# Convolution stage of a conditioned FFN kernel: products taken sum by sum round six banks, all input sums on GpSimd, LoRA products of two samples in column halves

## The chip, the cores and the metric

The kernel runs on one core of a Trainium2 chip. The metric is the device time in microseconds (us) of one execution. Before the change the median of three runs is 2779.08 us (2778.58 to 2780.98). All operands are fp32; the program is one launch with three stages after a prologue: convolution, projection, attention-like lookup.

## The reference

For each of 32 samples (`x` is 32 x 128 channels x 2048) two layers are added to `x`. Only the first half of the first one is touched here:

```python
out = lax.conv_general_dilated(x, weight, window_strides=(1,), padding=[(4, 4)],
                               feature_group_count=4)          # 9 taps, 128 -> 128 channels
out = out + (c @ c_weight.T)[:, :, None] + bias[None, :, None]  # the context row of a sample
# then the FFN of layer 0, on out.reshape(8, 1024, 2048):
base = x @ kernel + bias                                        # the projection stage
Ax   = einsum('bri,bti->btr', A_eff, x_flat)                    # LoRA products, r = 32
Ax_s = einsum('ri,bti->btr', lora_A_shared, x_flat)             # shared LoRA products, r = 32
```

`A_eff` is one 32 x 2048 matrix for each group of four samples. The convolution stage writes the convolved sample (`scr_ct`) and both LoRA products of it (`scr_ax`, 64 x 128) to HBM; the projection stage reads them back.

## The kernel before, in words

The function `convolve` runs five engine programs side by side, joined by semaphores; nothing is planned, the order is the order in which the code is written.

The 2048 positions of a sample are folded into 4 phases, so the convolution becomes products with 128 x 128 weights (`taps`), for 4 channel groups. Two neighbouring outputs share work: four input sums or differences `ein[0..3]` (128 x 1024 each, made of shifted views `tap(n, k)` of the sample buffer `xb`) are multiplied with four combined tap matrices. For one sample that gives 4 sums (`k`) x 2 output halves (`jc`) = 8 groups of 4 products; a group fills one PSUM bank (128 x 512). An fp32 product of the program is two matmul records in the trace (1024 products, 2048 records at line 452).

- **TensorE** (`group`, line 452) takes the sums in the order 1, 2, 0, 3, first all four for output half 0, then for half 1, and counts finished groups in `conv_mm`. Between them stand the LoRA products of the sample before (`adapter`, line 461): 16 products with a 128 x 64 weight (`la`), accumulated in rows 0 to 63 of bank 6 or 7, in two blocks of 8. TensorE works on 6 banks by the table `banks`; two banks are used twice in a sample.
- **VectorE** makes one of the four input sums (`inputs`, line 511), and takes the banks out: `centre` (531) adds the context row, `sides` (538, 539) makes even and odd outputs, `even` (545) and `odd` (551) add the last two banks. That is 10 steps of 128 x 512 a sample, counted in `conv_out`. In every odd sample it also makes `klo` (564), the low part of a kernel slice for the projection.
- **GpSimd** makes the other three differences (435, 438, 441), each after TensorE has read the old content of that `ein` buffer, counted in `e_pool`. It also issues the loads of the kernel slices `kraw` (425) and of `la` (431).
- **SyncE** loads `xb` (75) for sample n once the sums of sample n - 2 are made, and the context rows `crow` (71).
- **ScalarE** makes `khi` (595), stores each finished sample `ct` (597), copies the LoRA products out of PSUM (600) and stores them (602).

`ct`, `la`, `xb`, `crow` have two buffers each, `ein` one for each sum. TensorE and VectorE run 8 samples written out and then loops of 8.

Of the kernel before, what the change touches and what calls it, by code (L numbers as in the profile page):

```python
# [357 lines left out]
def convolve(nc, ps, a, scr, khi, klo, kraw, taps, xb, crow, done_sems):  # L358
# [5 lines left out]
    BODY = 2 * SPB  # L364
    AHEAD = SPB
    GROUPS_MM, STEPS_OUT = 8, 10
    banks = (0, 1, 2, 3), (4, 5, 0, 2)
    with ExitStack() as ctx:
        at = Places(nc, ctx, "conv")
        ct = [at.sb(f"ct{i}", [P, KC, C]) for i in range(2)]  # L370
        la = [at.sb(f"la{i}", [P, KC, 2 * R]) for i in range(2)]
        axs = [at.sb(f"axs{i}", [2 * R, P]) for i in range(2)]
# [8 lines left out]
        la_in = [at.sem(f"la_in{i}") for i in range(2)]  # L381

        e_dve, e_pool = at.sem("e_dve"), at.sem("e_pool")
# [6 lines left out]
        ct_st = [at.sem(f"ct_st{i}") for i in range(2)]  # L390
# [3 lines left out]
        def tap(u, k):  # L394

            return xb[u % 2][:, :, k:k + M - 1:2]

        @block.sync
        def _(sp):
            for n in range(2, N):  # L400
# [6 lines left out]
                load_ctx(sp, scr, crow, crow_in, n, n % 2)  # L407
            for i in range(2):
                sp.wait_ge(ct_st[i], 16 + 16 * N // 2)
                sp.wait_ge(ax_st[i], 16 + 16 * N // 2)  # L410

        @block.gpsimd
        def _(pool):
            kern = kernel_chunks(a, 0)
            pool.sem_clear(done_sems)
            for i in range(2):
                pool.sem_inc(x_in[i], 16)
                pool.sem_inc(crow_in[i], 16)
            for n in range(N):
                if n % 2 == 0:  # L420
                    kc = n // 2

                    if kc >= 2:
                        pool.wait_ge(k_lo, kc - 1)
                    pool.dma_start(kraw[:, kc, :], kern[kc // QC, kc % QC]).then_inc(k_in[kc % 2], 16)
                if n % SPB == 0:
                    b = n // SPB

                    if b >= 2:
                        pool.wait_ge(ax_mm, SPB * (b - 1) + AHEAD)  # L430
                    pool.dma_start(la[b % 2][:, :, :], scr["la"][b]).then_inc(la_in[b % 2], 16)
                pool.wait_ge(x_in[n % 2], 16 * (n // 2 + 1))
                if n:
                    pool.wait_ge(conv_mm, GROUPS_MM * (n - 1) + 6)
                pool.tensor_tensor(ein[2][:, :, :], tap(n, 2), tap(n, 1), ALU.subtract).then_inc(e_pool, 1)
                if n:
                    pool.wait_ge(conv_mm, GROUPS_MM * (n - 1) + 7)
                pool.tensor_tensor(ein[0][:, :, :], tap(n, 0), tap(n, 2), ALU.subtract).then_inc(e_pool, 1)
                if n:
                    pool.wait_ge(conv_mm, GROUPS_MM * (n - 1) + 8)  # L440
                pool.tensor_tensor(ein[3][:, :, :], tap(n, 1), tap(n, 3), ALU.subtract).then_inc(e_pool, 1)

        @block.tensor
        def _(pe):
            pe.sem_inc(ax_mm, AHEAD)

            def group(u, k, jc):

                bank = ps[banks[jc][k]]
# [6 lines left out]
            def adapter(n, i, u, first):  # L456

                if first and u % SPB == 0:
                    pe.wait_ge(la_in[u // SPB], 16 * (i + 1))
                for kc in range(0 if first else QC, QC if first else KC):  # L460
                    mm = pe.matmul(ps[6 + u % 2][0:2 * R, 0:P], la[u // SPB][:, kc, :], ct[u % 2][:, kc, :],  # L461
                                   start=(kc == 0), stop=(kc == KC - 1))
                if not first:
                    mm.then_inc(ax_mm, 1)

            def sample(i, u, start=False):
                n = BODY * i + u
                done, now = STEPS_OUT * n, STEPS_OUT * (n + 1)
                ahead = (n - 1, i, u - 1) if u else (n - 1, i - 1, BODY - 1)

                pe.wait_ge(e_dve, n + 1)
                pe.wait_ge(conv_out, done + 9)
                group(u, 0, 0)
                pe.wait_ge(e_pool, 3 * n + 1)
                group(u, 1, 0)
                pe.wait_ge(e_pool, 3 * n + 2)
                pe.wait_ge(conv_out, done + 10)
                group(u, 2, 0)

                if not start:  # L480
                    pe.wait_ge(ax_out, n)
                    adapter(*ahead, True)
                pe.wait_ge(e_pool, 3 * n + 3)
                group(u, 3, 0)
                group(u, 0, 1)
                group(u, 1, 1)
                pe.wait_ge(conv_out, now + 1)
                group(u, 2, 1)
                if not start:
                    adapter(*ahead, False)  # L490
                pe.wait_ge(conv_out, now + 4)
                group(u, 3, 1)

            for u in range(BODY):
                sample(0, u, start=(u == 0))
            with pe.Fori(1, N // BODY) as i:
                for u in range(BODY):
                    sample(i, u)
            pe.wait_ge(conv_out, STEPS_OUT * (N + 1))
            pe.wait_ge(ax_out, N)  # L500
            adapter(N - 1, N // BODY - 1, BODY - 1, True)
            adapter(N - 1, N // BODY - 1, BODY - 1, False)

        @block.vector
        def _(dve):
            dve.sem_inc(conv_out, STEPS_OUT)

            def inputs(t2, u):

                dve.wait_ge(x_in[u % 2], 16 * (t2 + 1))  # L510
                dve.tensor_tensor(ein[1][:, :, :], tap(u, 1), tap(u, 2), ALU.add).then_inc(e_dve, 1)  # L511

            def sample(i, u, last=False):
                n = BODY * i + u
                t2 = BODY // 2 * i + u // 2
                mm, out = GROUPS_MM * n, STEPS_OUT * (n + 1)

                def spread(jc, par):
                    rows = ct[u % 2][:, QC * jc + PH * par:QC * jc + PH * (par + 1), :]
                    return rows.rearrange("p q (g o) -> p g q o", g=GROUPS)  # L520
# [4 lines left out]
                row = crow[u % 2][:, :].rearrange("p (g o) -> p g o", g=GROUPS)  # L525
                row = row.unsqueeze(2).to_broadcast([P, GROUPS, PH, GC])

                def centre(jc):

                    dve.wait_ge(conv_mm, mm + 4 * jc + 1)  # L530
                    dve.tensor_tensor(wide(vt[jc]), wide(ps[banks[jc][0]]), row, ALU.add).then_inc(conv_out, 1)

                def sides(jc):

                    dve.wait_ge(conv_out, out + 5 * jc + 1)
                    dve.wait_ge(conv_mm, mm + 4 * jc + 2)
                    side = wide(ps[banks[jc][1]])
# [3 lines left out]
                def even(jc):  # L541

                    dve.wait_ge(conv_out, out + 5 * jc + 2)
                    dve.wait_ge(conv_mm, mm + 4 * jc + 3)
                    dve.tensor_tensor(spread(jc, 0), spread(jc, 0), wide(ps[banks[jc][2]]), ALU.add).then_inc(conv_out, 1)

                def odd(jc):

                    dve.wait_ge(conv_out, out + 5 * jc + 3)
                    dve.wait_ge(conv_mm, mm + 4 * jc + 4)  # L550
                    dve.tensor_tensor(spread(jc, 1), spread(jc, 1), wide(ps[banks[jc][3]]),  # L551
                                      ALU.subtract).then_inc(conv_out, 1)

                dve.wait_ge(crow_in[u % 2], 16 * (t2 + 1))
                centre(0)

                dve.wait_ge(ax_mm, n - 1 + AHEAD)
                dve.wait_ge(ct_st[u % 2], 16 * (t2 + 1))
                sides(0)
                even(0)  # L560
                if u % 2:
                    kc = BODY // 2 * i + u // 2
# [13 lines left out]
            inputs(0, 0)  # L576
            with dve.Fori(0, N // BODY - 1) as i:
                for u in range(BODY):
                    sample(i, u)
            for u in range(BODY):  # L580
# [1035 lines left out]
```

## Time and profile before

| | |
|---|---|
| median of 3 runs | 2779.08 us |
| profiled execution: its own time / its span | 2777.03 / 2775.3 us |
| TensorE busy over the span | 2680.1 us, 97% |
| first to last matmul of the convolution stage | 120.16 to 488.78 us |
| one sample in that stage, steady | 11.32 us |
| first matmul of the projection | 497.88 us |

Times in the trace count from the span's start. "PE" is TensorE's matmul, "PEld" its weight load, which overlaps it, DVE is VectorE, ACT ScalarE, POOL GpSimd, SP SyncE. Matmuls are pipelined: a record lasts longer than the distance to the next one, so busy time of a group of records is counted once where they overlap. L452 is line 452 of the kernel above. "SPq" and "ACTq" rows are issues of DMAs.

### The profile page before, as it was taken

Reading aid. Unit: us, or ns where it says so; the run is one execution under the profiler, and the core shown is the slowest. Engines: PE = TensorE matmul, PEld = TensorE weight load, DVE = VectorE, ACT = ScalarE, POOL = GpSimd, SP = SyncE. Lnnn points to the kernel's source line nnn. Section 1 sums busy time; section 2 is a strip of 40 time slices with the busy share of each in tenths; the row PEclk is TensorE's granted clock in tenths of the full one; section 3 lists DMA queues with packets and bytes.
Section 4 is the critical chain, followed back from the end, with each engine's and each line's share of the span. In section 5 each row is a group of like instructions: output and inputs, shape, how many; then the busy total and the mean of one; then the engine's idle time right before and its main releaser. Section 6 shows DMA issues by size and latency. Waiting matters only on the chain. (4 is left out here: it accounts for less than half of the span.)

```text
span 2775.3 us, 40168 instructions
## 1 busy us (share of the span) xinstructions
PE 2680.1 (97%) x14804; PEld 2290.2 (83%) x14804; DVE 1394.7 (50%) x2528; ACT 676.2 (24%) x1187; POOL 282.0 (10%) x256
## 2 busy tenths in 40 slices
PE   6599999899999999999999999999997999999998
PEld 4499999788888888887888888888887999999997
DVE  2377776233433334345443333333336676676766
ACT  0000000122222222223222222222223444444443
POOL 0155655000000000001000000000001000000000
PEclk9799999999999999999999999999999999999999
DMA  7666665432333333335333233333344443434443
GB/s 221 209 227 236 227 230 182 136 111 105 126 119 124 107 117 119 112 127 216 120 127 126 103 116 117 124 119 111 118 140 175 156 162 138 166 149 166 151 150 123
DMA packets 131148, 409.88 MB, mean 148 GB/s; under 512 B 28536, under 2 KB 51584, under 8 KB 105328
## 3 DMA queue, kind: packets, MB, share of 16 engines
q1 hardware_dynamic: 85136, 201.45, 21.8%
q10 hardware_dynamic: 30528, 137.38, 12.1%
q0 software_dynamic: 15424, 70.22, 7.6%
q8 instruction: 40, 0.66, 0.1%
q14 instruction: 20, 0.16, 0.0%
HBM read 264.95 MB, written 144.05 MB: 147 GB/s over the span
## 5 line engine op out<-in xcount | busy, mean ns | idle before, releaser
L1002 PE MATMUL bank<-khi,proj_chi 128*128 128x512 f32 x2048 | 812.3, 397 | 13.6 <-DVE proj_clo L821 13.6
L1002 PE MATMUL bank<-klo,proj_chi 128*128 128x512 f32 x2048 | 806.4, 394 | 0.0
L1002 PE MATMUL bank<-khi,proj_clo 128*128 128x512 f32 x2048 | 647.1, 397 | 0.0
L821 DVE TENSOR_TENSOR proj_clo<-raw,proj_chi 128x512 fp32r<-128x512 f32 x256 | 176.3, 689 | 604.7 <-ACT proj_chi L805 603.0
L1002 PEld LDWEIGHTS bank<-khi,proj_chi 128*128 128x128 f32 x2048 | 385.5, 188 | 105.2 <-issue 13.7
L1002 PEld LDWEIGHTS bank<-klo,proj_chi 128*128 128x128 f32 x2048 | 385.5, 188 | 95.2
L1002 PEld LDWEIGHTS bank<-khi,proj_clo 128*128 128x128 f32 x2048 | 385.4, 188 | 94.6
L805 ACT ACTIVATE proj_chi<-raw 128x512 fp32r<-128x512 f32 x256 | 161.3, 632 | 1087.3 <-PE bank L1002 758.9
L452 PE MATMUL bank<-taps,conv_e 128*128 128x128 f32 x2048 | 248.5, 280 | 7.5 <-DVE conv_e L511 4.8
L452 PEld LDWEIGHTS bank<-taps,conv_e 128*128 128x128 f32 x2048 | 235.9, 193 | 18.9 <-issue 11.9
L1168 PE MATMUL bank<-wh,zh 128*128 128x288 f32 x1024 | 227.2, 303 | 0.6 <-DVE zl L1363 0.6
L1168 PE MATMUL bank<-wh,zl 128*128 128x288 f32 x1024 | 219.9, 296 | 0.0
L1168 PE MATMUL bank<-wl,zh 128*128 128x288 f32 x1024 | 219.4, 296 | 0.0
L847 DVE TENSOR_TENSOR proj_yo<-bank,proj_yo 128x512 f32<-128x512 f32 x128 | 82.4, 686 | 212.3 <-PE bank L1002 206.9
L1168 PEld LDWEIGHTS bank<-wh,zh 128*128 128x128 f32 x1024 | 165.4, 190 | 3.6 <-DVE zl L1363 1.0
L1168 PEld LDWEIGHTS bank<-wh,zl 128*128 128x128 f32 x1024 | 165.1, 189 | 0.0
L1168 PEld LDWEIGHTS bank<-wl,zh 128*128 128x128 f32 x1024 | 164.7, 189 | 0.0
L740 POOL DMA_DIRECT2D proj_braw<-scr_lb x32 | 15.8, 495 | 1447.7 <-PE bank L1014 1447.4
L1271 ACT ACTIVATE zh<-bank 128x512 fp32r<-128x512 f32 x128 | 76.4, 597 | 261.4 <-PE bank L1155 260.9
L1363 DVE TENSOR_TENSOR zl<-bank,zh 128x512 fp32r<-128x512 f32 x128 | 88.1, 688 | 94.7 <-ACT zh L1271 93.0
L461 PE MATMUL bank<-conv_ct,conv_la 128*64 128x128 f32 x1024 | 125.3, 276 | 0.8 <-DVE conv_ct L551 0.8
L461 PEld LDWEIGHTS bank<-conv_ct,conv_la 128*64 128x64 f32 x1024 | 110.1, 137 | 8.5 <-DVE conv_ct L551 1.0
(196 smaller groups left out, 2933.3 us busy)
## 6 DMA issues: line engine op xcount, KB each, us to landing
raw<-scr_ct SPq DMA_DIRECT2D x64, 1024.0 KB, 5.0
xb<-in_xph SPq DMA_DIRECT2D x32, 1024.0 KB, 8.2
scr_ct<-conv_ct ACTq DMA_DIRECT2D x32, 1024.0 KB, 5.3
proj_yo<-in_x SPq DMA_DIRECT2D x64, 512.0 KB, 3.6
scr_z<-proj_zo ACTq DMA_DIRECT2D x64, 512.0 KB, 2.7
scr_yz<-proj_yo ACTq DMA_DIRECT2D x64, 512.0 KB, 2.6
raw<-scr_z SPq DMA_DIRECT2D x32, 1024.0 KB, 4.8
att_yz<-scr_yz POOLq DMA_DIRECT2D x32, 1024.0 KB, 5.1
```

The costliest lines, as they stand in the source:

```text
L452: mm = pe.matmul(bank[:, g * P:(g + 1) * P], lhs[:, g, P * jc:P * (jc + 1)], taps[:, tap_of, g, :], start=True, stop=True)
L461: mm = pe.matmul(ps[6 + u % 2][0:2 * R, 0:P], la[u // SPB][:, kc, :], ct[u % 2][:, kc, :], start=(kc == 0), stop=(kc == KC - 1))
L740: pool.dma_start(braw[i * AR:i * AR + R, :], scr["lb"][b][:, cols]).then_inc(b_in, 16)
L805: act.activation(chi[:, QK * j:QK * (j + 1), :], craw[u % 2][:, QK * j:QK * (j + 1), :], ACT.Copy).then_inc(c_hi, 1)
L821: dve.tensor_tensor(clo[:, s, :], craw[u % 2][:, s, :], chi[:, s, :].bitcast(F32), ALU.subtract).then_inc(c_lo, 1)
L847: add = dve.tensor_tensor(yo[u % 2][:, s], ps[2 * (u % 2) + h][:, :], yo[u % 2][:, s], ALU.add)
L1002: mm = pe.matmul(out[h][:, :], lhs[:, kc, :], rhs[:, kc, h * BANK:(h + 1) * BANK], start=(kc == 0 and lhs is chi and rhs is khi), stop=(kc ...
L1168: mm = pe.matmul(u_ps[h][:, 0:HW], lhs[:, k, :], w[:, k, h * HW:(h + 1) * HW], start=(k == 0 and lhs is zh and w is wh), stop=(k == KC - 1 ...
L1271: act.activation(zh[:, T4 * j:T4 * (j + 1), :], t_ps[j % 2][:, :].rearrange("p (k c) -> p k c", c=P), ACT.Copy).then_inc(z_hi, 1)
L1363: dve.tensor_tensor(zl[:, s, :], t_ps[j % 2][:, :].rearrange("p (k c) -> p k c", c=P), zh[:, s, :].bitcast(F32), ALU.subtract).then_inc(z_ ...
```

## The change

The stage's five programs are rewritten, prologue and later stages stay as they are. In words:

- TensorE takes each sum for both output halves in turn, so one `ein` buffer is free after two groups. Group number i (8 in a sample) uses bank i mod 6, and waits for the VectorE step that took out group i - 6 (`freed`).
- All four input sums are on GpSimd, in the order in which TensorE wants them. VectorE's add (line 511) is gone, with its semaphore `e_dve`.
- The loads of `kraw` and `la` are issued by SyncE, between the loads of `xb` and `crow`. `la` has one buffer, and is reloaded after the pair that read it last.
- LoRA products are taken for two samples at a time, in every even sample from the third on: for each of 16 slices one product of the first sample into rows 0 to 63 of the bank, and one of the second into rows 64 to 127. `ct` has three buffers for that. One copy and one store serve the pair.
- VectorE takes the banks out in the same order: both centres, both sides, both evens, (klo), both odds.
- All 32 samples are written out; there are no loops and no register arithmetic left in this stage.

```diff
-    banks = (0, 1, 2, 3), (4, 5, 0, 2)
+    CT = 3
+    RING = 6
+    def bank_of(n, k, jc):
+        return ps[(GROUPS_MM * n + JC * k + jc) % RING]
+    def freed(n, k, jc):
+        i = GROUPS_MM * n + JC * k + jc - RING
+        return STEPS_OUT * (i // GROUPS_MM) + (1, 2, 4, 6, 7, 8, 9, 10)[i % GROUPS_MM] if i >= 0 else 0
...
         @block.sync
+            load_k(0)
+            sp.dma_start(la[:, :, :], scr["la"][0]).then_inc(la_in, 16)
             for n in range(2, N):
-                sp.wait_ge(e_dve, n - 1)
-                sp.wait_ge(e_pool, 3 * (n - 1))
+                sp.wait_ge(e_pool, 4 * (n - 1))
                 load_x(sp, a, xb, x_in, n, n % 2)
-                sp.wait_ge(conv_out, STEPS_OUT * n)
+                sp.wait_ge(conv_out, STEPS_OUT * (n - 1))
                 load_ctx(sp, scr, crow, crow_in, n, n % 2)
+                if n % 2 == 0:
+                    load_k(n // 2)
+                if n % SPB == 2 and n > SPB:
+                    sp.wait_ge(ax_mm, SPB // 2 * (n // SPB))
+                    sp.dma_start(la[:, :, :], scr["la"][n // SPB]).then_inc(la_in, 16)
...
         @block.gpsimd
             for n in range(N):
+                if n >= 2:
+                    pool.wait_ge(x_in[n % 2], 16 * (n // 2))
+                for pos, (i, lhs, op, rhs) in enumerate(((1, 1, ALU.add, 2), (2, 2, ALU.subtract, 1),
+                                                         (0, 0, ALU.subtract, 2), (3, 1, ALU.subtract, 3))):
+                    if n:
+                        pool.wait_ge(conv_mm, GROUPS_MM * (n - 1) + 2 * (pos + 1))
+                    pool.tensor_tensor(ein[i][:, :, :], tap(n, lhs), tap(n, rhs), op).then_inc(e_pool, 1)
...
         @block.tensor
+            def adapter(pair, jc):
+                if jc == 0:
+                    pe.wait_ge(conv_out, STEPS_OUT * (2 * pair + 2))
+                    pe.wait_ge(la_in, 16 * (pair // 2 + 1))
+                    if pair >= 2:
+                        pe.wait_ge(ax_out, pair - 1)
+                for kc in range(QC * jc, QC * (jc + 1)):
+                    for v in range(2):
+                        mm = pe.matmul(ps[6 + pair % 2][2 * R * v:2 * R * (v + 1), 0:P], la[:, kc, :],
+                                       ct[(2 * pair + v) % CT][:, kc, :], start=(kc == 0), stop=(kc == KC - 1))
+                if jc:
                     mm.then_inc(ax_mm, 1)
...
+            for n in range(N):
+                pair = n // 2 - 1 if n and n % 2 == 0 else None
+                pe.wait_ge(e_pool, 4 * n + 1)
+                group(n, 0, 0)
+                group(n, 0, 1)
+                pe.wait_ge(e_pool, 4 * n + 2)
+                group(n, 1, 0)
+                group(n, 1, 1)
+                if pair is not None:
+                    adapter(pair, 0)
+                pe.wait_ge(e_pool, 4 * n + 3)
+                group(n, 2, 0)
+                group(n, 2, 1)
+                if pair is not None:
+                    adapter(pair, 1)
+                pe.wait_ge(e_pool, 4 * n + 4)
+                group(n, 3, 0)
+                group(n, 3, 1)
+            for jc in range(JC):
+                adapter(N // 2 - 1, jc)
...
         @block.vector
                 centre(0)
+                centre(1)
+                if n >= CT:
+                    dve.wait_ge(ax_mm, (n - CT) // 2 + 1)
+                    dve.wait_ge(ct_st[n % CT], 16 * (n // CT))
                 sides(0)
+                sides(1)
                 even(0)
+                even(1)
...
                 odd(0)
-                centre(1)
-                if not last:
-                    dve.wait_ge(conv_mm, mm + 5)
-                    inputs(BODY // 2 * i + (u + 1) // 2, u + 1)
-                sides(1)
-                even(1)
                 odd(1)
```

TensorE, one sample of before in the steady part (names: `conv_e1` is `ein[1]`, `conv_la1` and `conv_ct1` are buffer 1 of `la` and `ct`; x4 are the four products of a group, x8 a block of LoRA products):

```order
L452 MATMUL bank0<-taps,conv_e1 128x128 x4
L452 MATMUL bank1<-taps,conv_e2 128x128 x4
L452 MATMUL bank2<-taps,conv_e0 128x128 x4
L461 MATMUL bank7<-conv_ct1,conv_la1 64x128 x8
L452 MATMUL bank3<-taps,conv_e3 128x128 x4
L452 MATMUL bank4<-taps,conv_e1 128x128 x4
L452 MATMUL bank5<-taps,conv_e2 128x128 x4
L452 MATMUL bank0<-taps,conv_e0 128x128 x4
L461 MATMUL bank7<-conv_ct1,conv_la1 64x128 x8
L452 MATMUL bank2<-taps,conv_e3 128x128 x4
```

TensorE of the changed kernel, from the last sum of an odd sample to the first two LoRA products in the even one after it:

```order
L460 MATMUL bank0<-taps,conv_e3 128x128 x4
L460 MATMUL bank1<-taps,conv_e3 128x128 x4
L460 MATMUL bank2<-taps,conv_e1 128x128 x4
L460 MATMUL bank3<-taps,conv_e1 128x128 x4
L460 MATMUL bank4<-taps,conv_e2 128x128 x4
L460 MATMUL bank5<-taps,conv_e2 128x128 x4
L473 MATMUL bank7<-conv_ct2,conv_la 64x128
L473 MATMUL bank7<-conv_ct0,conv_la 64x128
```

A sum now stands twice in a row, and the LoRA products of two samples alternate: the last two rows go on in turn to 16 products (8 of each sample), which is a block; odd samples have none. Over a pair of samples there are two blocks of 16 instead of four of 8.

GpSimd of before, from the issue of a `kraw` and an `la` load over two samples' first sums:

```order
L425 DMA kraw<-in_kernel 128x1024 [waits conv_k_lo]
L431 DMA conv_la<-scr_la 128x1024
L435 TENSOR_TENSOR conv_e<-xb 128x1024 [waits conv_conv_mm,conv_x_in0]
L438 TENSOR_TENSOR conv_e<-xb 128x1024 [waits conv_conv_mm]
L441 TENSOR_TENSOR conv_e<-xb 128x1024 [waits conv_conv_mm]
L435 TENSOR_TENSOR conv_e<-xb 128x1024 [waits conv_conv_mm,conv_x_in1]
```

SyncE of the changed kernel, two samples of the steady part:

```order
L75 DMA xb<-in_xph 128x4x512 [waits conv_e_pool]
L71 DMA crow<-scr_crow 128x128 [waits conv_conv_out]
L75 DMA xb<-in_xph 128x4x512 [waits conv_e_pool]
L71 DMA crow<-scr_crow 128x128 [waits conv_conv_out]
L415 DMA kraw<-in_kernel 128x1024 [waits conv_k_lo]
L431 DMA conv_la<-scr_la 128x1024 [waits conv_ax_mm]
L75 DMA xb<-in_xph 128x4x512 [waits conv_e_pool]
```

Both loads moved from GpSimd's queue into SyncE's, ahead of the `xb` load of every odd sample; GpSimd has only the four sums of a sample left.

## Rows read from the trace of the kernel before

**Rows 1.** The page's busy times: us, share of the span, instructions.
```profile
PE 2680.1 (97%) x14804; PEld 2290.2 (83%) x14804; DVE 1394.7 (50%) x2528; ACT 676.2 (24%) x1187; POOL 282.0 (10%) x256
```

**Rows 2.** Windows (stretch, length, busy us by engine, granted clock, DMA share, GB/s).
```profile
300.00:400.00 100.00, 100.00 (x850) 94.79 (x849) 70.90 (x102) 6.67 (x13) 59.08 (x33) 1.00 0.65 235
92.00:100.00 8.00, 7.97 (x25) 2.08 (x26) 4.12 (x7) 0.00 (x0) 0.00 (x0) 0.71 1.03 415
```

**Rows 3.** Waits from 130 to 485 us: who for whom, us, times, longest.
```profile
PE bank L452 <- DVE conv_ct L545: 1.1, 1, 1.1
POOL conv_e L435 <- PE bank L452: 142.5, 31, 5.4
```

**Rows 4.** Timeline of a steady sample: start, us, instruction, count, wait before it.
```profile
300.74 0.68 DVE L539 TENSOR_TENSOR conv_ct<-conv_vt,bank 128x512 f32<-128x512 f32 x1
301.33 0.68 DVE L545 TENSOR_TENSOR conv_ct<-conv_ct,bank 128x512 f32<-128x512 f32 x1
...
301.97 3.84 PE L452 MATMUL bank<-taps,conv_e 128*128 128x128 f32 x32
...
305.74 1.96 PE L461 MATMUL bank<-conv_ct,conv_la 128*64 128x128 f32 x16
...
307.63 3.84 PE L452 MATMUL bank<-taps,conv_e 128*128 128x128 f32 x32
...
310.72 2.57 POOL L435 TENSOR_TENSOR conv_e<-xb 128x1024 f32<-128x1024 f32 x1 [5.03 <-PE bank L452]
```

**Rows 5.** Timeline of TensorE in the prologue, 97.9 to 115.4 us, and clock there.
```profile
97.93 1.94 PE L270 MATMUL bank<-pro_loraB,pro_G 128*64 128x512 f32 x8
99.80 1.06 PE L277 MATMUL bank<-pro_keysT,pro_wrT 64*48 64x512 f32 x2
100.78 14.56 PE L281 MATMUL bank<-pro_wvd,pro_avT 128*128 128x128 f32 x128
97.90:100.80 2.90, 2.90 (x13) 0.58 (x11) 2.07 (x3) 0.00 (x0) 0.00 (x0) 1.00 1.07 390
```

**Rows 6.** Groups by line, 130 to 485 us: busy us, mean ns, idle before.
```profile
L452 PEld LDWEIGHTS bank<-taps,conv_e 128*128 128x128 f32 x2001 | 228.2, 192 | 11.9 <-issue 11.9
L461 PE MATMUL bank<-conv_ct,conv_la 128*64 128x128 f32 x992 | 121.6, 276 | 0.0
L461 PEld LDWEIGHTS bank<-conv_ct,conv_la 128*64 128x64 f32 x992 | 106.6, 137 | 7.5
L438 POOL TENSOR_TENSOR conv_e<-xb 128x1024 f32<-128x1024 f32 x31 | 58.7, 1892 | 0.0
L564 DVE TENSOR_TENSOR klo<-kraw,khi x12 | 14.6, 1217 | 0.0
```

**Rows 7.** The `xb` load: its line, and its time from issue to landing.
```profile
L75 SPq DMA_DIRECT2D xb<-in_xph x32: 550/551/630, 74.3 to 452.9; - x32
DMA to landing us min/median/max: 5.4/8.2/11.1
```

**Rows 8.** Timeline at the stage's start, and a window of it.
```profile
118.88 1.23 DVE L511 TENSOR_TENSOR conv_e<-xb 128x1024 f32<-128x1024 f32 x1 [0.55 <-POOLq L415]
120.16 1.70 PE L452 MATMUL bank<-taps,conv_e 128*128 128x128 f32 x8 [4.82 <-DVE conv_e L511]
123.44 8.56 PE L452 MATMUL bank<-taps,conv_e 128*128 128x128 f32 x56 [1.58 <-POOL conv_e L435]
133.12 2.92 PE L452 MATMUL bank<-taps,conv_e 128*128 128x128 f32 x24 [1.12 <-DVE conv_ct L545]
123.40:127.40 4.00, 3.96 (x17) 3.82 (x18) 1.28 (x2) 1.06 (x1) 3.69 (x2) 0.50 0.31 128
```

**Rows 9.** Timeline at the stage's end.
```profile
483.06 1.16 PE L452 MATMUL bank<-taps,conv_e 128*128 128x128 f32 x8
484.33 0.69 DVE L551 TENSOR_TENSOR conv_ct<-conv_ct,bank 128x512 f32<-128x512 f32 x1 [1.99 <-PE bank L452]
485.07 3.71 PE L461 MATMUL bank<-conv_ct,conv_la 128*64 128x128 f32 x32 [0.85 <-DVE conv_ct L551]
```

More of the change, by code:

```diff
@@ L380, in convolve @@
         crow_in = [at.sem(f"crow_in{i}") for i in range(2)]
-        la_in = [at.sem(f"la_in{i}") for i in range(2)]
-        e_dve, e_pool = at.sem("e_dve"), at.sem("e_pool")
+        la_in = at.sem("la_in")
+        e_pool = at.sem("e_pool")
         conv_mm = at.sem("conv_mm")
@@ L388, in convolve, with tap, load_k @@
         ax_out = at.sem("ax_out")
-        ct_st = [at.sem(f"ct_st{i}") for i in range(2)]
+        ct_st = [at.sem(f"ct_st{i}") for i in range(CT)]
         ax_st = [at.sem(f"ax_st{i}") for i in range(2)]
         block = ctx.enter_context(nc.Block())
-        def tap(u, k):
-            return xb[u % 2][:, :, k:k + M - 1:2]
+        def tap(n, k):
+            return xb[n % 2][:, :, k:k + M - 1:2]
         @block.sync
         def _(sp):
+            kern = kernel_chunks(a, 0)
+            def load_k(kc):
+                if kc >= 2:
+                    sp.wait_ge(k_lo, kc - 1)
+                sp.dma_start(kraw[:, kc, :], kern[kc // QC, kc % QC]).then_inc(k_in[kc % 2], 16)
+            load_k(0)
+            sp.dma_start(la[:, :, :], scr["la"][0]).then_inc(la_in, 16)
@@ L408, in _ @@
+            for i in range(CT):
+                sp.wait_ge(ct_st[i], 16 * len(range(i, N, CT)))
             for i in range(2):
-                sp.wait_ge(ct_st[i], 16 + 16 * N // 2)
-                sp.wait_ge(ax_st[i], 16 + 16 * N // 2)
+                sp.wait_ge(ax_st[i], 16 * N // 4)
         @block.gpsimd
         def _(pool):
-            kern = kernel_chunks(a, 0)
             pool.sem_clear(done_sems)
-            for i in range(2):
-                pool.sem_inc(x_in[i], 16)
-                pool.sem_inc(crow_in[i], 16)
@@ L419, in _ @@
             for n in range(N):
[L420 to L440, printed above, removed]
@@ L443, in _, with group @@
         @block.tensor
         def _(pe):
-            pe.sem_inc(ax_mm, AHEAD)
-            def group(u, k, jc):
-                bank = ps[banks[jc][k]]
+            def group(n, k, jc):
+                bank = bank_of(n, k, jc)
+                if freed(n, k, jc):
+                    pe.wait_ge(conv_out, freed(n, k, jc))
                 lhs, tap_of = ((ein[1], 1), (ein[2], 3), (ein[0], 0), (ein[3], 2))[k]
@@ L454, in group @@
                 mm.then_inc(conv_mm, 1)
[L456 to L463, printed above, removed]
-                    mm.then_inc(ax_mm, 1)
@@ L466, in sample @@
[L466 to L502, printed above, removed]
+            def adapter(pair, jc):
[9 more added lines that the diff above has]
+                if jc:
+                    mm.then_inc(ax_mm, 1)
@@ L504, in _, with sample @@
+            for jc in range(JC):
+                adapter(N // 2 - 1, jc)
         @block.vector
         def _(dve):
[L506 to L516, printed above, removed]
+            def sample(n):
+                mm, out = GROUPS_MM * n, STEPS_OUT * n
@@ L518, in spread @@
                 def spread(jc, par):
-                    rows = ct[u % 2][:, QC * jc + PH * par:QC * jc + PH * (par + 1), :]
+                    rows = ct[n % CT][:, QC * jc + PH * par:QC * jc + PH * (par + 1), :]
                     return rows.rearrange("p q (g o) -> p g q o", g=GROUPS)
@@ L523, in wide @@
                     return t[:, :].rearrange("p (g q o) -> p g q o", g=GROUPS, q=PH)
-                row = crow[u % 2][:, :].rearrange("p (g o) -> p g o", g=GROUPS)
+                row = crow[n % 2][:, :].rearrange("p (g o) -> p g o", g=GROUPS)
                 row = row.unsqueeze(2).to_broadcast([P, GROUPS, PH, GC])
                 def centre(jc):
-                    dve.wait_ge(conv_mm, mm + 4 * jc + 1)
-                    dve.tensor_tensor(wide(vt[jc]), wide(ps[banks[jc][0]]), row, ALU.add).then_inc(conv_out, 1)
+                    dve.wait_ge(conv_mm, mm + 1 + jc)
+                    dve.tensor_tensor(wide(vt[jc]), wide(bank_of(n, 0, jc)), row, ALU.add).then_inc(conv_out, 1)
                 def sides(jc):
-                    dve.wait_ge(conv_out, out + 5 * jc + 1)
-                    dve.wait_ge(conv_mm, mm + 4 * jc + 2)
-                    side = wide(ps[banks[jc][1]])
+                    dve.wait_ge(conv_out, out + 1 + jc)
+                    dve.wait_ge(conv_mm, mm + 3 + jc)
+                    side = wide(bank_of(n, 1, jc))
                     dve.tensor_tensor(spread(jc, 0), wide(vt[jc]), side, ALU.add).then_inc(conv_out, 1)
@@ L566, in sample @@
                 odd(0)
-                centre(1)
-                if not last:
-                    dve.wait_ge(conv_mm, mm + 5)
-                    inputs(BODY // 2 * i + (u + 1) // 2, u + 1)
-                sides(1)
-                even(1)
-                odd(1)
[L576 to L580, printed above, removed]
-                sample(N // BODY - 1, u, last=(u == BODY - 1))
+                odd(1)
@@ L583, in _ @@
+            for n in range(N):
+                sample(n)
         @block.scalar
         def _(act):
[L585 to L602 removed]
@@ L604, in _, with adapter @@
-            with act.Fori(0, N // 4) as i:
-                for u in range(4):
-                    sample(i, u)
+            pairs = scr["ax"].rearrange("(t w) r p -> t (w r) p", w=2)
+            def adapter(pair):
+                act.wait_ge(ax_mm, pair + 1)
+                if pair >= 2:
+                    act.wait_ge(ax_st[pair % 2], 16 * (pair // 2))
+                act.activation(axs[pair % 2][:, :], ps[6 + pair % 2][:, 0:P], ACT.Copy).then_inc(ax_out, 1)
+                act.wait_ge(ax_out, pair + 1)
+                act.dma_start(pairs[pair], axs[pair % 2][:, :]).then_inc(ax_st[pair % 2], 16)
@@ new lines, in _ @@
+            for n in range(N):
+                if n % 2 == 0:
+                    kc = n // 2
+                    act.wait_ge(k_in[kc % 2], 16 * (kc // 2 + 1))
+                    act.activation(khi[:, kc, :], kraw[:, kc, :], ACT.Copy).then_inc(k_hi, 1)
+                    if n:
+                        adapter(n // 2 - 1)
+                act.wait_ge(conv_out, STEPS_OUT * (n + 1))
+                act.dma_start(scr["ct"][n], ct[n % CT][:, :, :].rearrange("p k c -> p (k c)")).then_inc(ct_st[n % CT], 16)
```

48 lines of the change are left out of this document (15 added, 33 removed).

## The prediction

> **What bounds the kernel now.** I read the page's busy times first: TensorE is busy for 97% of the span [rows 1], so the question for any stage is whether it computes there or only looks busy while it waits. The window of the steady convolution, 300 to 400 us, answers for this stage: TensorE 100 of 100 us at clock 1.00, VectorE 71, GpSimd 59, DMA share 0.65 [rows 2]. The waits from 130 to 485 us agree: TensorE waited once, for 1.1 us; GpSimd waited 142.5 us for TensorE [rows 3]. So the stage's time is the number of matmul records times their distance, and the timeline gives that distance: a block of 32 convolution records starts at 301.97, the block of 16 LoRA records after it at 305.74, the next convolution block at 307.63 [rows 4]. Half a sample is 5.66 us, a sample 11.32, a pair of samples 22.64. What changes no record's distance and adds no wait to TensorE is worth nothing here.
>
> **Distances.** 128 records of the same 128x128 shape take 14.56 us without a break [rows 5]. The last one counts with its full 0.28 us [rows 6], so one is (14.56 - 0.28) / 127 = 0.112 us. LoRA records alone: 32 in 3.71 us [rows 9], (3.71 - 0.28) / 31 = 0.110. Half a sample is then 32 x 0.112 + 16 x 0.110 = 5.34, and the missing 0.32 us is the change of shape, there and back, once for each LoRA block.
>
> **The LoRA pairs** are the large term. Before, a pair of samples has four blocks of 16 records: 4 x (1.76 + 0.32) = 8.32 us. After, it has two blocks of 32 records, in which products for rows 0 to 63 and 64 to 127 alternate. What that is worth depends on whether two halves run at once. The trace has this form in the prologue: line 270 writes two row halves of one bank with 128x64 weights. Eight of its records, 512 columns each, take 1.94 us at clock 1.00; right after, two records of 512 columns in a single file take 1.06 us [rows 5]. Eight in a file would take some 3.9 us (1.06 less a last record of about 0.59 is 0.47 for each step; 7 x 0.47 + 0.59). They took half of that, so two run at once. Bounds for a block of 32 records: in pairs 16 x 0.110 + 0.32 = 2.08 us, in a file 32 x 0.110 + 0.32 = 3.84 us. I take 2.08, the end where the row of the same form lies; with 128 columns that row has no likeness, which is why the other end stays in the range. A pair of samples becomes 2 x 64 x 0.112 + 2 x 2.08 = 14.34 + 4.16 = 18.50 us, 4.14 less than 22.64.
>
> The Trainium skill speaks against this: "TensorE: Matmul & The Clock Gate", Part 3, says that a weight load overlaps running matmuls only when its row group differs, and both halves here use all rows. By it the loads would stand between the pairs. This case's trace disagrees for one width: convolution weights load for 192 ns each, all rows, while records follow at 0.112 us [rows 6, 5]. By the trace the block stays at 2.08 and the sum below at 2711; by the rule it would be 2781, the fifth rival.
>
> **Do the others keep up at 18.50 a pair?** An odd sample now has no LoRA block and lasts 64 x 0.112 = 7.17 us, an even one 11.33.
>
> GpSimd: four sums of 1.89 us [rows 6], 7.57 a sample, 15.1 a pair. The add is not shown on GpSimd; below is VectorE's 1.23 for it [rows 8], above the 2.57 of line 435 [rows 4], and I take the 1.89 of the two subtractions. Line 435 is the one that lies beside VectorE's add from SBUF to SBUF; that add goes, and of this kind only klo stays, once a pair, so I add 0.7: 15.8 of 18.5. It fits in time as well: the sum for the next sample may start once TensorE has read the old one, a quarter of a sample in, and is wanted only when that sample begins its quarter, 7 us or more after that.
>
> VectorE: ten steps a sample. In a row they start 0.60 us apart [rows 4], 0.69 with a wait; with klo 1.22 [rows 6] a pair takes 13 to 15 us. It is tight in the odd sample: the first side step starts when group 2 is out, about 2.9 us in, then six steps (3.6), klo (1.15), two steps (1.3): done at 8.9 us, 1.7 after TensorE's end. The next bank that TensorE needs by then (six groups back) was taken out at 4.1, and the LoRA block that waits for the whole sample stands 3.6 us into the next one. Covered, by 1.8 us.
>
> DMA: the same bytes in 18.5 / 22.64 of the time, so share 0.65 becomes 0.79 and 235 GB/s 288; the chip moved 415 at a share of 1.03 [rows 2]. Moving the loads costs more thought: SyncE runs its issues in order, so `xb` of an odd sample now queues behind 0.5 MB of `kraw` and, every fourth sample, 0.5 MB of `la`. Issued about 2.1 us into the sample two before, it must land 16.5 us in. Landing took 5.4 to 11.1 us with those loads beside it on the other queue [rows 7], so it lands at 13.2 or before; 3 us are left. The waits SyncE meets on the way (VectorE's sample done, the LoRA pair done) end before its `xb` wait does. ScalarE makes half as many LoRA copies; it was idle most of the time.
>
> **Start and end.** GpSimd makes the first sum in 1.90 instead of 1.23 us [rows 8]: +0.5, as a wait of 0.55 goes. In sample 0 TensorE ran at half clock until about 127.4, with a stall for GpSimd before, and sample 1 began at 133.12, 13.0 us after the first record [rows 8]. Now the sums arrive every 1.9 us, faster than 16 records at half clock (17 records in 4.0 us [rows 8], about 3.5), so 32 records run until 127.4 and 32 at 0.112 after it: 10.4 us. At the end, before: last convolution record over at 484.22, VectorE's last step at 485.02, 32 LoRA records until 488.78 [rows 9]. After: VectorE ends 1.7 us later than TensorE, then 64 records in pairs, 3.7.
>
> **Sum.** Before, 120.16 to 488.78: 368.6 us. After: 0.5 + 10.4 + 31 x 7.17 (222.3) + 15 pairs x 4.16 (62.4) + 1.7 + 3.7 = 301.0. The stage is 67.6 shorter. What follows starts on the stage's end and is unchanged. The profiled execution took 2777.0, so 2709.4; the median of the runs is 2.1 above it: 2711.5, and I say 2711.
>
> **Rivals.**
> 1. Two halves run at once, but a pair takes longer than a single record, half-way to the file: the block is 16 x 0.165 + 0.32 = 2.96, 0.88 x 32 blocks = +28: 2739. For it: no row here has fp32 records of 128 columns closer than 0.110, and line 270 had four times the time for each load and issue. Against: its pairs show no loss at all.
> 2. They don't overlap, and the change does not do what it says: 3.84 a block, +56: 2768. Still 11 better than before, since half of the shape changes are gone. Against: rows 5.
> 3. GpSimd becomes the bound: all sums at the 2.57 of line 435, 20.6 a pair, 2.1 x 15.5 = +33: 2744. Against: lines 438 and 441 ran beside VectorE's steps from PSUM at 1.89.
> 4. `xb` lands late behind the queue: from 16.5 us on, each us more costs 16 pairs one us; at 18 us +24: 2735. Against: 11.1 is the most so far.
> 5. A weight load of 137 ns [rows 6] stands open ahead of each pair: 16 x 0.247 + 0.32 = 4.27 a block, +70: 2781, no change.
> 6. Slower: each change of the half is charged like a change of shape, 0.16 us one way: 32 x 0.110 + 0.32 + 16 x 0.16 = 6.4 a block, +138: 2849. It decides from 0.02 us for one change on, where a block costs the 4.2 of two old ones. For it: before, a LoRA block always stayed in one half. Against: at 0.16 each, line 270's eight records, which change halves too, could not end in 1.94.
>
> **Chances.** Forecast 0.66 (own range 2703 to 2722: sample 0 at full clock is 3 less, short waits some more), rival 1 0.10, 2 0.07, 3 0.06, 4 0.04, 5 0.02, 6 0.05. The range 2703 to 2745 leaves out rivals 2, 5 and 6, and some of the forecast's edges. Faster by over 0.2% (5.6 us, about what a measurement tells from none) are the forecast and rivals 1 to 4: 0.93; 0.02 within; 0.05 slower.
>
> **What would show it.** Right: convolution records at 0.112 us without waits; a block of 32 LoRA records over in about 2.1 us, with two starting together; even samples of 11.3 and odd ones of 7.2 us; TensorE at 100% in the stage, last LoRA record near 421 us; DMA share near 0.8. Wrong: a LoRA block of 3 us or more (rivals 1, 2, 5, 6 by its length), GpSimd without idle time and TensorE waiting for `conv_e` (3), or GpSimd waiting for `xb` (4).

## The result and the profile after

The changed kernel takes 2711.74 us (median of 4 runs, 2709.07 to 2713.07); the kernel before, on the same chip, 2779.51 (2778.58 to 2780.98). The ratio is 0.9755, 95% interval 0.9739 to 0.977. Forecast were 2711 us in a range of 2703 to 2745.

The profile of the changed kernel shows an execution of 2713.07 us with a span of 2711.4. First the page's busy times (us, share of the span, instructions):

```profile
PE 2614.3 (96%) x14804; PEld 2233.7 (82%) x14804; DVE 1370.0 (51%) x2496; ACT 671.6 (25%) x1171; POOL 322.7 (12%) x264
```

TensorE has as many records as before [rows 1] and is busy 65.8 us less. Nothing was left out: the same records stand closer together. The window of the steady convolution (columns as in [rows 2]) says the same:

```profile
300.00:400.00 100.00, 100.00 (x1030) 97.08 (x1030) 80.61 (x115) 6.68 (x10) 87.14 (x45) 1.00 0.74 280
```

The 100 us hold 1030 records, where it was 850 [rows 2]; TensorE is busy for all of the window in both, at clock 1.00, so busy time alone doesn't tell them apart. The others came up: VectorE from 71 to 81 us, GpSimd from 59 to 87, the DMA share from 0.65 to 0.74.

The timeline of TensorE over one pair of samples (start, us, instruction, count) is the view that decides between the forecast and its rivals:

```profile
297.25 12.77 PE L460 MATMUL bank<-taps,conv_e 128*128 128x128 f32 x112
309.95 1.97 PE L473 MATMUL bank<-conv_ct,conv_la 128*64 128x128 f32 x32
311.85 2.05 PE L460 MATMUL bank<-taps,conv_e 128*128 128x128 f32 x16
313.83 1.97 PE L473 MATMUL bank<-conv_ct,conv_la 128*64 128x128 f32 x32
315.73 2.50 PE L460 MATMUL bank<-taps,conv_e 128*128 128x128 f32 x20
```

From the convolution records behind one pair's second block to those behind the next pair's is the period: 297.25 to 315.73, 18.48 us. A LoRA block of 32 records takes 1.97 us, as long as the block of 16 did [rows 4]: two halves run at once, with no loss that shows. No row here has a wait in brackets. The waits from 130 to 425 us (engine, line, whom it waited for: us, times, longest) have those of TensorE and GpSimd as follows:

```profile
POOL conv_e L448 <- PE bank L460: 20.9, 16, 2.0
POOL conv_e L448 <- DMA xb<-in_xph: 17.0, 12, 2.8
...
PE bank L473 <- DVE conv_ct L540: 1.7, 1, 1.7
```

In this stretch TensorE waits once, at the stage's end, for VectorE's last step. GpSimd, which waited 142.5 us for TensorE [rows 3], has 20.9 of this wait left, and 17.0 for `xb`. It is close to being needed all the time, but TensorE never waits for it here.

The timeline of the stage's start and of its last LoRA products gives its length:

```profile
120.70 23.29 POOL L448 TENSOR_TENSOR conv_e<-xb 128x1024 f32<-128x1024 f32 x12 [112.16 <-POOLq L85]
122.64 21.07 PE L460 MATMUL bank<-taps,conv_e 128*128 128x128 f32 x160 [5.89 <-POOL conv_e L448]
...
419.05 3.71 PE L473 MATMUL bank<-conv_ct,conv_la 128*64 128x128 f32 x64 [1.73 <-DVE conv_ct L540]
```

The stage lasts from 122.64 to 422.76 (419.05 + 3.71), 300.1 us where it was 368.6 [rows 8, 9]: 68.5 shorter. The span is only 63.9 shorter. In this execution the prologue was over 1.4 us later, and the first sum, now on GpSimd, cost another 1.1. A further 2.3 us went behind the stage's end: 0.8 in the projection, 1.0 in TensorE's wait ahead of the projection's last products, and 0.5 in the third stage. The wait, before and after:

```profile
2093.91 0.77 PE L983 MATMUL bank<-proj_yh,proj_agh 128*128 128x512 f32 x1 [4.72 <-DVE proj_yl L864]
```

```profile
2029.53 0.77 PE L965 MATMUL bank<-proj_yh,proj_agh 128*128 128x512 f32 x1 [5.76 <-DVE proj_yl L846]
```

The traces of the changed kernel and of the nine experiments agree on this: in all ten the prologue is over at 116.2 to 117.5 us, where it was 115.3 before, and this wait is 5.6 to 6.1 us. Neither piece of the program was edited. There is one trace of the kernel before, so whether the change or chance brings this stays open. This execution is also the longest of the four, 1.3 us over their median.

### The profile page after: what moved, and what is told of

Read it like the earlier page. It is cut to its first block and busy times, and to the rows that moved or that the text cites. A ratio compares the mean times of both kernels' runs of the same rounds, so it can differ in the third digit from the quotient of the medians.

```text
span 2711.4 us, 39495 instructions
## 1 busy us (share of the span) xinstructions
PE 2614.3 (96%) x14804; PEld 2233.7 (82%) x14804; DVE 1370.0 (51%) x2496; ACT 671.6 (25%) x1171; POOL 322.7 (12%) x264
## 5 line engine op out<-in xcount | busy, mean ns | idle before, releaser
L448 POOL TENSOR_TENSOR conv_e<-xb 128x1024 f32<-128x1024 f32 x128 | 253.4, 2012 | 150.2 <-POOLq L85 112.2
L460 PE MATMUL bank<-taps,conv_e 128*128 128x128 f32 x2048 | 239.8, 279 | 5.9 <-POOL conv_e L448 5.9
L722 POOL DMA_DIRECT2D proj_braw<-scr_lb x32 | 15.8, 492 | 1448.1 <-PE bank L996 1448.1
L1422 DVE SCALAR_TENSOR_TENSOR att_yz<-bank,att_g,att_yz 128x512 f32<-128x512 f32 x128 | 90.1, 744 | 3.5 <-PE bank L1201 2.5
```

Source lines behind the costliest of these rows:

```text
L448: pool.tensor_tensor(ein[i][:, :, :], tap(n, lhs), tap(n, rhs), op).then_inc(e_pool, 1)
L1422: dve.scalar_tensor_tensor(out=yz[u][:, s], in0=o_ps[h % 2][:, :], scalar=g[11][:, 0:1], in1=yz[u][:, s], op0=ALU.mult, op1=ALU.add).then_ ...
```

## The experiments

All but the diffs below is the changed kernel. Medians are compared with its 2711.74 us; ratios are to the kernel before, with 95% intervals. The kernel before ran beside each experiment and took 2778.8 to 2779.7 us, so a difference of about 1 us between medians says nothing. A `...` in a diff stands for lines left out.

**The concurrency by itself.** Both products of a pair go to rows 0 to 63, the second sample's to the next bank; ScalarE copies twice.

```diff
-                        mm = pe.matmul(ps[6 + pair % 2][2 * R * v:2 * R * (v + 1), 0:P], la[:, kc, :],
+                        mm = pe.matmul(ps[6 + v][0:2 * R, 0:P], la[:, kc, :],
...
```

> The changed kernel, but both LoRA products of a pair go to rows 0 to 63, the first sample's to bank 6 and the second's to bank 7 (two copies instead of one). Theory (the gain is that two column halves run at once): a block of 32 LoRA records takes 32 x 0.109 + 0.34 = 3.8 us instead of 2.1, 32 blocks cost +56 us, so about 2768 us (2762 to 2773); what is left against before, some 11 us, are the shape changes that the pairing saves and the start. Rival (the gain comes from the new order of the sums and from GpSimd): it stays below 2725.

Measured: 2768.64 us (2766.75 to 2770.28), ratio 0.9956 (0.994 to 0.9973). Its timeline, and its group of all LoRA records from 130 to 470 us (columns as in [rows 6]):

```profile
302.75 3.71 PE L473 MATMUL bank<-conv_ct,conv_la 128*64 128x128 f32 x32
```

```profile
L473 PE MATMUL bank<-conv_ct,conv_la 128*64 128x128 f32 x960 | 111.2, 274 | 0.0
```

The same group of the changed kernel, from 130 to 418 us:

```profile
L473 PE MATMUL bank<-conv_ct,conv_la 128*64 128x128 f32 x960 | 59.0, 276 | 0.0
```

A single record lasts as long in both (274 and 276 ns); 960 of them cover 111.2 us in a single file and 59.0 in pairs. So 57 of the 68 us are column halves that run at once. The other 11 are the rest of the change (two blocks for four, the order of the sums, the start), which no run here takes apart.

**The same products, one half after the other.** Rows 0 to 63 and 64 to 127 as before, but all eight products of one sample first.

```diff
-                for kc in range(QC * jc, QC * (jc + 1)):
-                    for v in range(2):
+                for v in range(2):
+                    for kc in range(QC * jc, QC * (jc + 1)):
```

> The changed kernel with both halves, but in a block first the 8 products of the first sample, then the 8 of the second, not in alternation. Theory (TensorE starts matmuls in the order of the program, so two halves overlap only where neighbours in the stream differ): only the border overlaps, a block takes about 3.7 us, about 2765 us (2758 to 2770). Rival (it looks far enough ahead to pair them): 2712 as now.

Measured: 2753.8 us (2753.56 to 2755.67), ratio 0.9905 (0.9888 to 0.9922): a miss, below the range.

```profile
312.18 3.33 PE L473 MATMUL bank<-conv_ct,conv_la 128*64 128x128 f32 x32
```

A block takes 3.33 us, between 1.97 for alternating halves and 3.71 for a single file. The saving of 0.38 is about 3.5 records of 0.110 [rows 9]: the second half begins before the first has ended, but only by a few records. The concurrency therefore depends on the order of the instructions, not on the halves alone.

**The add back on VectorE.** The first input sum is made by VectorE, behind both `even` steps; GpSimd makes three.

```diff
...
                 even(1)
+                if n + 1 < N:
+                    inputs(n + 1)
...
```

> The changed kernel with the first input sum back on VectorE, after the even steps of the sample before; GpSimd makes three. Theory (a VectorE instruction that reads two operands from SBUF and a GpSimd instruction shut each other out for whole instructions, as klo at 2.2 us and the GpSimd sums beside it at 2.88 us show): each add takes 1.2 to 3 us on VectorE, which has 14.9 of 18.5 us a pair in use; with 4.4 more it is over, so 2715 to 2730 us. Rival (the add costs its 1.22 us and both engines have room): 2712 as now.

Measured: 2742.28 us (2740.84 to 2743.95), ratio 0.9864 (0.9847 to 0.988): slower as expected, but beyond the expected range. The window of the steady part, the waits of TensorE, and VectorE's two groups with operands from SBUF:

```profile
300.00:400.00 100.00, 91.74 (x942) 87.52 (x941) 95.99 (x113) 6.68 (x10) 60.04 (x30) 1.00 0.69 261
```

```profile
PE bank L461 <- DVE conv_e L509: 22.2, 15, 1.8
```

```profile
L509 DVE TENSOR_TENSOR conv_e<-xb 128x1024 f32<-128x1024 f32 x29 | 65.1, 2243 | 0.0
L568 DVE TENSOR_TENSOR klo<-kraw,khi 128x1024 fp32r<-128x1024 f32 x14 | 40.8, 2914 | 0.0
```

VectorE is busy for 96 of 100 us and TensorE waits for its add. The add takes 2.24 us here, where it took 1.23 alone at the stage's start [rows 8], and `klo` behind it takes 2.91. At this place of its program VectorE has no room for it within a pair of 18.5 us, and the kernel is 30 us slower; another place was not tried.

**The loads back on GpSimd.** `kraw` and `la` are issued ahead of the sums, as before the change. The waits that belong to the issues (for an earlier `klo`, and for the pair that read `la` last) move with them; from 130 us on GpSimd never sits idle for more than 0.1 us ahead of an issue, so they cost it nothing.

```diff
-                if n % 2 == 0:
-                    load_k(n // 2)
...
             for n in range(N):
+                if n % 2 == 0:
...
+                    pool.dma_start(kraw[:, kc, :], kern[kc // QC, kc % QC]).then_inc(k_in[kc % 2], 16)
...
+                    pool.dma_start(la[:, :, :], scr["la"][n // SPB]).then_inc(la_in, 16)
```

> The changed kernel with the loads of kraw and la issued by GpSimd at the same points of its program, as before the change. Theory (TensorE is the bound and xb has 3 us of room either way): 2712 us within 3; GpSimd waits less than its 17 us for xb but spends 0.57 us on each of 24 issues. Rival (the queue in which they stand matters): more than 5 us to either side.

Measured: 2747.37 us (2744.88 to 2749.39), ratio 0.9879 (0.9863 to 0.9896): 36 us slower, a plain miss. The waits name VectorE, the timeline of GpSimd, VectorE and TensorE in turn shows why:

```profile
PE bank L468 <- DVE conv_ct L535: 31.1, 14, 7.3
```

```profile
305.43 0.57 POOL L430 DMA_DIRECT2D kraw<-in_kernel  x1
306.00 0.53 POOL L435 DMA_DIRECT2D conv_la<-scr_la  x1
306.54 7.46 POOL L443 TENSOR_TENSOR conv_e<-xb 128x1024 f32<-128x1024 f32 x4
...
309.92 5.17 DVE L553 TENSOR_TENSOR klo<-kraw,khi 128x1024 fp32r<-128x1024 f32 x1
...
316.34 1.97 PE L468 MATMUL bank<-conv_ct,conv_la 128*64 128x128 f32 x32 [2.12 <-DVE conv_ct L535]
```

GpSimd issues two loads (1.1 us), then makes its four sums without a gap until 314.00. `klo`, which takes 1.22 us alone [rows 6], begins at 309.92 and ends at 315.09, 1.09 after the last sum: it got nowhere while GpSimd ran. VectorE's two `odd` steps stand behind it, and the LoRA block waits for them. Over the 16 of them (ns, shortest, median, longest; first row the changed kernel, second this one):

```profile
L558 DVE TENSOR_TENSOR klo<-kraw,khi x16: 1216/2216/2843, 139.4 to 416.6; 128x1024 fp32r<-128x1024 f32 x16
```

```profile
L553 DVE TENSOR_TENSOR klo<-kraw,khi x16: 1215/4912/10396, 139.8 to 453.0; 128x1024 fp32r<-128x1024 f32 x16
```

The Trainium skill has a rule for this: "SBUF — State Buffer", section "Who interferes with whom", says that VectorE and GpSimd share one pair of ports, that this pair is an exclusive lock, and that a VectorE instruction with two SBUF inputs contends for it with a GpSimd instruction that reads SBUF. The rows agree: `klo` and the sums are such instructions, and `klo` takes 5.17 us here instead of 1.22.

Sums without a gap are not enough by themselves to keep `klo` out. In the changed kernel they stand just as close, and yet it gets in behind one of them (the sum that it passes then takes 2.88 us instead of 1.90):

```profile
299.38 10.30 POOL L448 TENSOR_TENSOR conv_e<-xb 128x1024 f32<-128x1024 f32 x5 [1.14 <-PE bank L460]
...
305.71 2.22 DVE L558 TENSOR_TENSOR klo<-kraw,khi 128x1024 fp32r<-128x1024 f32 x1
```

One difference is how early TensorE has finished with the `ein` buffer of the next sum. By the records' ends that is 0.4 to 0.6 us before the running sum is over in 14 of 15 cases of the changed kernel (1.0 us in the other), and 1.0 to 3.1 us before with the loads on GpSimd, where the sums come late. That this decides which engine goes next was not tested.

**The same, with `klo` behind both `odd` steps.** If `klo` in VectorE's way is the cause, the stage gets its time back; if the GpSimd issues themselves are, it doesn't.

```diff
...
                 odd(0)
                 odd(1)
+                if n % 2:
+                    low()
```

> The kernel with the loads on GpSimd (2747 us), and klo moved behind the two odd steps of its sample. Theory (that kernel is slow because klo, 5.2 us long beside a row of GpSimd sums without a gap, holds up VectorE's odd steps, for which the LoRA block waits): with klo behind them the block waits no more, 2708 to 2720 us, though klo itself stays long. Rival (GpSimd's issues or xb cost the time): 2740 or more.

Measured: 2729.98 us (2727.61 to 2733.39), ratio 0.9824 (0.9809 to 0.9839): 17 of the 36 us came back, between what the theory and what its rival expected. The waits that are left (130 to 425 us), and the landing of `la` (us, shortest, median, longest) in this kernel and then in the changed one:

```profile
POOL conv_e L443 <- DMA xb<-in_xph: 50.6, 14, 6.0
...
PE bank L468 <- DVE conv_vt L514: 10.0, 5, 2.3
...
PE bank L468 <- DVE conv_ct L521: 2.7, 1, 2.7
...
PE bank L468 <- issue: 1.0, 1, 1.0
```

```profile
DMA to landing us min/median/max: 4.8/10.0/10.9
```

```profile
DMA to landing us min/median/max: 4.9/7.0/8.5
```

LoRA blocks still wait, seven times, 13.7 us in all. The rows name VectorE's `centre` and a side step, but the block doesn't depend on those. There are seven reloads of `la`, and each of the seven blocks began 0.09 us after its `la` had landed (one at 302.96, `la` at 302.87). It is the load that is late. It was late with `klo` in its old place too: in the block shown there TensorE was ready at 314.22 and `la` landed at 315.84, so removing the wait for `klo` could not give all of it back.

**The same again, with the `la` load back on SyncE.** Only `kraw` stays on GpSimd.

> The kernel of 2730 us (loads on GpSimd, klo behind the odd steps) with the load of la back on SyncE; only kraw stays on GpSimd. Theory (of the 18 us that were left, most are LoRA blocks that wait for la, which GpSimd issues late and which then takes 10 us beside kraw and xb): 2710 to 2718 us, no LoRA block waits over 0.5 us. Rival (xb, landing 14 us after its issue, is the rest): 2724 or more, TensorE waiting for conv_e.

Measured: 2720.01 us (2717.99 to 2731.5), ratio 0.98 (0.9778 to 0.9823): 10 more came back, 2 us short of the expected range. Its LoRA blocks wait no longer, but for the last one at the stage's end:

```profile
PE bank L454 <- DVE conv_vt L513: 5.9, 2, 3.2
...
PE bank L467 <- DVE conv_ct L534: 0.9, 1, 0.9
```

The last 8 us above the changed kernel lie in the spread of these four executions (2717.99 to 2731.5); the two profiled ones are 5.3 apart. What the profile shows of them are the two waits of TensorE for `centre`, 5.9 us together, and behind them stands `klo` again. The second of the two, from the timeline of 198 to 213 us:

```profile
197.87 11.15 POOL L442 TENSOR_TENSOR conv_e<-xb 128x1024 f32<-128x1024 f32 x6
...
199.01 11.10 DVE L552 TENSOR_TENSOR klo<-kraw,khi 128x1024 fp32r<-128x1024 f32 x1
...
210.85 2.36 PE L454 MATMUL bank<-taps,conv_e 128*128 128x128 f32 x19 [3.21 <-DVE conv_vt L513]
```

Six sums ran without a gap, `klo` ended 1.1 us after the last of them, and `centre` of the next sample stood behind it.

**How near GpSimd is to the bound.** The fourth sum is made twice, 1.9 us more a sample.

```diff
+                    if pos == 3:
+                        pool.tensor_tensor(ein[i][:, :, :], tap(n, lhs), tap(n, rhs), op).then_inc(e_twice, 1)
+                        pool.wait_ge(e_twice, n + 1)
```

> The changed kernel with the fourth input sum made twice, so GpSimd has ten instructions for a pair of samples instead of eight. Theory (GpSimd is at 87% and is the next bound): 10 x 1.9 plus about 1.3 for klo and semaphores, 20.3 us a pair against 18.5, +28 us from that alone, 2735 to 2755; TensorE then waits for conv_e or for VectorE behind a longer klo. Rival (GpSimd has room): 2712 as now.

Measured: 2733.08 us (2730.66 to 2735.25), ratio 0.9832 (0.9817 to 0.9847), a little under the expected range.

```profile
300.00:400.00 100.00, 96.09 (x972) 91.65 (x971) 72.90 (x106) 6.68 (x10) 99.22 (x52) 1.00 0.73 264
```

```profile
PE bank L463 <- POOL conv_e L451: 13.2, 16, 1.8
```

GpSimd is busy for 99 of 100 us and TensorE waits for a sum once in each pair. Of about 61 us of added work (32 x 1.9) 21 show: the first 40 went into the 13 us in 100 that GpSimd had idle, some 39 over the stage. It is the next bound, and it isn't one in the changed kernel.

**One LoRA block for each pair.** Both halves of a pair's products together, behind the third sum.

```diff
-                if pair is not None:
-                    adapter(pair, 0)
                 pe.wait_ge(e_pool, 4 * n + 3)
                 group(n, 2, 0)
                 group(n, 2, 1)
                 if pair is not None:
+                    adapter(pair, 0)
                     adapter(pair, 1)
```

> The changed kernel with both LoRA blocks of a pair as one block of 64 records behind the third sum. Theory (each block costs 0.34 us for the change of shape there and back): 15 blocks fewer, -5 us, 2706 to 2708. Rival (the gap without convolution groups of 3.8 us leaves a wait elsewhere): 2711 or more.

Measured: 2707.26 us (2706.39 to 2709.37), ratio 0.9741 (0.9728 to 0.9754), 4.5 less than the changed kernel; the two ranges just touch (2709.37 and 2709.07). The traces say the same: this stage lasts from 122.25 to 416.80, 5.6 us less than the 300.1 of the changed kernel. Half of the remaining changes of shape are gone, 15 of them at the 0.32 us that the prediction read from [rows 4] make 4.8.

**The same, with `klo` behind both `odd` steps.**

> As the one with one block, and klo behind the odd steps in every odd sample. Theory (TensorE is the bound, klo matters only at the end, where VectorE's last step comes 1.2 us earlier): -6 us, 2704 to 2707. Rival (klo now delays the next sample's first steps, and so the banks): 2709 or more.

Measured: 2704.7 us (2703.4 to 2709.76), ratio 0.973 (0.9717 to 0.9743). A steady block, and the last one:

```profile
310.38 3.71 PE L473 MATMUL bank<-conv_ct,conv_la 128*64 128x128 f32 x64
...
414.74 3.71 PE L473 MATMUL bank<-conv_ct,conv_la 128*64 128x128 f32 x64 [0.85 <-DVE conv_ct L539]
```

The wait for VectorE's last step is 0.85 us instead of 1.73. This is the shortest median of all; its interval overlaps that of the version before it, so what `klo`'s place gives beyond the 0.9 us isn't settled.

## Why the prediction was right, step by step

- **Distances.** The convolution records kept theirs: 112 of them in 12.77 us are (12.77 - 0.28) / 111 = 0.1125. So the timeline's pair of 18.48 is the forecast 18.50 for the reason given.
- **The LoRA pairs.** A block of 32 was put at 2.08 with its change of shape. From start to start it took 1.90 (309.95 to 311.85), and a change is on top: the period less 128 x 0.1125 leaves 2.04 for each of two blocks. Single file costs 57 us more, where rival 2 had put +56 for it, so the term has the right size and the right cause.
- **Rivals 1, 2, 5 and 6** fall with the same rows: each needed a block of about 3 us or more. Rival 5 was the rule of the Trainium skill's page "TensorE: Matmul & The Clock Gate", Part 3, on weight loads. At the 137 ns of [rows 6] for each pair it would cost 16 x 0.137 = 2.2 us a block, more than the whole block takes. The trace decides against it for this shape.
- **GpSimd (rival 3).** Forecast 15.8 us of 18.5, 85%; measured 87 of 100. What was under-sized is `klo`: the prediction gave GpSimd 0.7 us for it and VectorE nothing. In the records `klo` takes 2.2 us instead of 1.2, and of 128 sums of 1.9 us in the median 15, one for each `klo` but the last, take up to 2.9:

```profile
L448 POOL TENSOR_TENSOR conv_e<-xb x128: 1887/1897/2884, 120.7 to 410.3; 128x1024 f32<-128x1024 f32 x128
```

  Each of the two loses 1 us to the other. The VectorE cover of 1.8 us in the odd sample thus shrank to about 0.8; it held.
- **VectorE and the add.** Moving it was costed by what GpSimd pays. The experiment with the add on VectorE shows what the other side had: with the add behind the `even` steps 30 of the 68 us are lost.
- **The loads.** This step was mis-sized. The prediction asked only whether SyncE's queue could bear the two loads (`xb` late, rival 4), and gave no price to what leaves GpSimd. `xb` landed after at most 10.4 us (median 8.9), below the 11.1 that it allowed for [rows 7], so rival 4 fell. The sign that it named for this rival, GpSimd waiting for `xb`, came all the same (12 times, 17.0 us): GpSimd was done with its other sums early, and every sum behind such a wait was still ready over 3 us before TensorE began it. The sign was badly chosen. With the loads on GpSimd the new order loses 36 us. Taken away one after the other, `klo` ahead of the `odd` steps is 17 of them and the issue of `la` 10; what is left is mostly `klo` again, by the profile. The sum came out right because it was made for the placement that the change has; had the diff left the loads where they were, the same working would have missed by 36 us.
- **Start and end.** Sample 0, sample 1 and half of sample 2 took 21.0 us to the first LoRA block; 10.4 + 7.17 + 3.58 = 21.15 were forecast. The last wait was put at 1.7 and measured 1.73. The first sum cost 1.1 instead of 0.5.
- **DMA.** A share of 0.79 at 288 GB/s was forecast, 0.74 at 280 measured: somewhat less, with no effect on the time.

From 120.16 on, without the prologue's 1.4 us, the stage took 422.76 - 1.4 - 120.16 = 301.2 us; the sum said 301.0.

That the median came within 1 us of the forecast is in part luck. All outside the stage was put at unchanged, and the profiled execution took 2713.07 us where 2709.4 were forecast: 1.4 more in the prologue and 2.3 behind the stage. The forecast added 2.1 us because the profiled execution of before lay below its median; that of the changed kernel lies 1.3 above its own.

## What to carry to other kernels

When TensorE is busy without a gap, count records and distances: only fewer records, closer ones or fewer changes of shape shorten such a stage, and products that fill half of the columns can run in pairs, as here, if the two halves alternate instruction by instruction. Then ask of each other engine whether it fits into the shorter period, and take the order within it seriously: a VectorE instruction with two SBUF operands belongs where nothing urgent stands behind it. Costing a move as "hidden" for the place it goes to is half the work; the place it leaves has a price too.

## What the runs showed of the hardware that was not expected

- Alternating column halves, 128 columns a record, show no loss at all (1.97 us for 32 records where 16 took 1.96 [rows 4]), while the same 32 in two runs of 16 take 3.33: only some 3 to 4 records overlap across the seam.
- A VectorE subtraction of two SBUF operands (1.22 us) lasted 5.2 us where GpSimd went on with its sums without a gap, and 11.1 us at most, beside six of them.
- A 0.5 MB load landed after 7.0 us in the median when SyncE issued it, 10.0 when GpSimd did, in the kernels with this schedule. Whether the queue or the moment of the issue makes this was not told apart.
